# First query cosine term on VectorE, and two of the three gathers issued from ScalarE's DMA queue

## The chip, the cores and the metric

The kernel runs on all 8 cores of one Trainium2 chip, one program on each, with different data. The time of a run is the device time of the slowest core, in microseconds. Before the change the median of three runs is 124.91 us (124.57 to 125.17).

## The reference

One transformer block on x of shape (4, 1024, 128): `x + attention(layernorm(x))`, then `x + mlp(layernorm(x))`.

```python
qkv = x @ c_attn_w.T + c_attn_b            # 16 heads of 8 elements
q_lat, k_lat, v_lat = q @ q2l_w.T + q2l_b, k @ kv2l_w.T + kv2l_b, v @ kv2l_w.T + kv2l_b   # 32 latents a head
q_lat = q_lat * cos + rotate_half(q_lat) * sin      # the same for k_lat
q_for_k = q_lat @ wqk_w.T + wqk_b
att = softmax(causal(q_for_k @ k_lat.T * 32 ** -0.5))
y = (att @ v_lat) @ l2o_w.T + l2o_b
y = y @ cproj_w.T + cproj_b
```

The MLP is three layers 128 to 512 to 512 to 128 whose weights are +1 or -1, with relu times 2 between them and a scale after each.

## The kernel before

Two cores share one of the four sequences. Each holds all 1024 keys and its own 512 queries. The 16 heads are worked in four groups (0 to 3) of four heads, so that 4 heads x 32 latents fill 128 partitions. The kernel is hand-scheduled: a sorted list `STEPS` is made from due times (`schedule()`), and each engine's block walks the same list and emits its part of each step in that order. Engines run their own streams in order and meet only at semaphores. The change alters neither the due times nor the order of the list.

The steps that matter here, in the order of the list:

- `('A', operand, n, kind)`: group 0's latents, which are made directly from the normalised x. `operand` is q or k, `n` the half of the tokens, `kind` 0 the cosine term and 1 the sine term. TensorE makes the latents (L789 for k, L786 for q), and the term is (latent + bias) x table. VectorE does this in one instruction straight from PSUM (L1338 for q, L1347 for k). A step that is in `FIRST_ON_POOL` goes another way: ScalarE copies latent + bias from PSUM to SBUF (L1137) and GpSimd multiplies it there by the table (L696). With kind 1 VectorE adds the two q terms (L1344); for k, n=0, VectorE makes the sum in 16 bits (L1354) and GpSimd in 32 bits (L721).
- `('K', 0, n)`: the high and low 16-bit parts of k. The low part of n=0 is GpSimd's (L744), and its 32-bit sum for n=1 is also GpSimd's (L726). ScalarE makes the high part of n=1 (L1175).
- `('W', 0, n)` and `('Q', 0, n)`: the product with `wqk` (TensorE L900), its high part (ScalarE L1189) and low part (VectorE L1379).
- `('J', n)`: TensorE projects q and k of all groups; ScalarE keeps high parts and the whole q (L1146, L1149, L1151), VectorE and GpSimd the low parts (L1369, L738), all in `qk_parts`.
- `('U', 0)`: the values of the first half, copied out by ScalarE (L1167).
- `('H', n)`: matmuls on zeros whose results nobody reads (L776), between the real ones.
- `('G',)`: the gathers. For each of groups 1, 2 and 3 two DMAs of 192 KB (L576) copy the group's 32 rows of `qk_parts` into `in_parts[g]`, from which TensorE makes that group's latents (L855). They wait for the low parts of both halves.
- `('N',)`: four late loads from HBM (L618 to L621), issued by SyncE.
- `('B', g, half, k)`: scores for the row maxima (TensorE L914, L924, L927, L935), reduced by VectorE (L1385). `('R', ...)` and `('M', ...)` finish the maxima: VectorE L1393, a transpose on TensorE (L942), a copy on ScalarE (L1200), and a small DMA by SyncE (L583).
- `('L', g, part, kind)`: the latents of groups 1 to 3 (TensorE L855, then ScalarE L1128 or VectorE L1315, L1319).

Before scores can be made, the parts of q and k are stacked by DMA (`stack_q` L567, `stack_k` L562); `wait_stacks` makes TensorE wait for them. SyncE issues most of these, in the order of the list: for half 1 of group 0 two of k high, one of k low, two of q high, one of q low, and behind them the gathers.

```python
elif what == "G":                                     # on ScalarE, L1138
    gather(act, [g for g in range(DIRECT, NG) if g in GATHER_ON_ACT])
elif step[0] == "G":                                  # on SyncE, L644
    gather(sp, [g for g in range(DIRECT, NG) if g not in GATHER_ON_ACT])
```

Of the kernel before, what the change touches and what calls it, by code (L numbers as in the profile page):

```python
# [89 lines left out]
def max_jobs(half):  # L90
# [9 lines left out]
    for i in range(half * TPH, (half + 1) * TPH):  # L100
# [54 lines left out]
GATHER_ON_ACT = ()  # L155
SHIFT_ON_ACT = ((2, 0),)
Z_ON_POOL = False
FIRST_ON_POOL = (('q', 0, 0),)
PARTS_ON_PE = False
Q_LO_ON_PE = False  # L160
D_AT = (-7.278, -6.274)
# [2 lines left out]
def schedule():  # L164
# [75 lines left out]
    for g in range(1, NG):  # L240
        here = steps.index(("W", g, 0)) + 1
        while here < len(steps) and steps[here][0] in "SVB" and steps[here][:2] != ("B", g) and here - steps.index(("W", g, 0)) < Q_LAG:
# [5 lines left out]
STEPS = schedule()  # L248
COS_FIRST, SIN_FIRST = ({step[1:3]: n for n, step in enumerate(s for s in STEPS if s[0] == "A" and s[3] == kind and s[1:] not in FIRST_ON_POOL)}
                        for kind in range(2))  # L250
FIRST_POOL = {step[1:]: n for n, step in enumerate(s for s in STEPS if s[0] == "A" and s[1:] in FIRST_ON_POOL)}

# [71 lines left out]
def build(nc, d):  # L324
    with ExitStack() as ctx:
# [243 lines left out]
        def gather(eng, groups):  # L569

            if groups:
                eng.wait_ge(k_lo_part, CHUNKS)
                eng.wait_ge(q_lo_part, CHUNKS)
            for g in groups:
                for half in range(2):
                    eng.dma_start(in_parts[g][half * 2 * L:(half + 1) * 2 * L, :],  # L576
                                  qk_parts[g * L:(g + 1) * L, :, :]).then_inc(gathered[g], DMA)
# [27 lines left out]
        def _(sp):  # L605
# [17 lines left out]
            for step in STEPS:  # L623
# [20 lines left out]
                elif step[0] == "G":  # L644
                    gather(sp, [g for g in range(DIRECT, NG) if g not in GATHER_ON_ACT])
                elif step[0] == "N":
# [450 lines left out]
        def _(act):  # L1097
# [20 lines left out]
            for step in STEPS:  # L1118
# [19 lines left out]
                elif what == "G":  # L1138
                    gather(act, [g for g in range(DIRECT, NG) if g in GATHER_ON_ACT])
                elif what == "Z":  # L1140
# [453 lines left out]
```

## Time and profile before

| | |
|---|---|
| median of three runs | 124.91 us |
| the profiled execution, device time | 125.18 us |
| span of its slowest core (core 1) | 123.1 us |
| spans of the eight cores | 121.3 to 123.1 us |
| TensorE busy | 109.7 us, 89% |
| VectorE busy | 92.0 us, 75% |
| ScalarE busy | 68.8 us, 56% |
| GpSimd busy | 49.2 us, 40% |

The spans leave about 2.1 us of the device time outside the first and last instruction. Busy shares are means over stages with different limits, so they are read by stage. All rows below are of core 1 unless their group says otherwise.

### The profile page before, as it was taken

Reading aid. Unit: us, or ns where it says so; the run is one execution under the profiler, and the core shown is the slowest. Engines: PE = TensorE matmul, PEld = TensorE weight load, DVE = VectorE, ACT = ScalarE, POOL = GpSimd, SP = SyncE. Lnnn points to the kernel's source line nnn. Section 1 sums busy time; section 2 is a strip of 40 time slices with the busy share of each in tenths; the row PEclk is TensorE's granted clock in tenths of the full one; section 3 lists DMA queues with packets and bytes.
Section 4 is the critical chain, followed back from the end, with each engine's and each line's share of the span. In section 5 each row is a group of like instructions: output and inputs, shape, how many; then the busy total and the mean of one; then the engine's idle time right before and its main releaser. Section 6 shows DMA issues by size and latency. Waiting matters only on the chain.

```text
span 123.1 us, 3108 instructions; the slowest of 8 cores (121.3 to 123.1 us)
## 1 busy us (share of the span) xinstructions
PE 109.7 (89%) x1168; PEld 69.8 (57%) x1168; DVE 92.0 (75%) x222; ACT 68.8 (56%) x148; POOL 49.2 (40%) x58
## 2 busy tenths in 40 slices
PE   5999768685979699999999999999999999888990
PEld 4785444532226464557555656666655686676880
DVE  1686598896899979999699859997873534367751
ACT  1222316711624599966597847746677988525340
POOL 2341743400799868998940000198000094010000
PEclk9999999998599999999999999999999999999998
DMA  3889422538795515134233000000000000000101
GB/s 91 175 224 262 152 88 77 168 80 191 147 239 196 185 63 171 45 128 148 81 105 106 1 0 5 3 1 5 0 1 6 1 3 5 0 5 0 43 0 43
DMA packets 8976, 9.98 MB, mean 81 GB/s; under 512 B 1057, under 2 KB 7521, under 8 KB 8961
## 3 DMA queue, kind: packets, MB, share of 16 engines
q1 hardware_dynamic: 7754, 8.97, 25.9%
q10 hardware_dynamic: 1208, 0.82, 2.3%
q8 instruction: 9, 0.15, 0.5%
q14 instruction: 5, 0.04, 0.1%
HBM read 3.61 MB, written 0.26 MB: 31 GB/s over the span
## 4 chain that ended last, share of the span: by engine, by line
PE 79%; DVE 8%; ACT 6%; issue 4%; POOL 1%; DVEq 0%; POOLq 0%
PE bank L984 14%; PE bank L964 14%; PE bank L914 9%; PE bank L1060 6%; PE bank L772 4%; DVE partial L1385 4%; PE bank L855 4%; PE bank L961 3%; PE bank L927 3%; PE bank L789 3%; PE bank L924 3%; PE bank L903 2%; PE bank L992 2%; PE bank L1090 1%; PE bank L942 1%
## 5 line engine op out<-in xcount | busy, mean ns | idle before, releaser
L1385 DVE TENSOR_REDUCE partial<-bank 128x1 f32<-128x512 f32 (+2 forms) x72 | 44.7, 683 | 5.4 <-PE bank L914 4.5
L1211 ACT ACTIVATE probs<-bank 128x512 f32<-128x512 f32 (+2 forms) x80 | 40.2, 564 | 13.1 <-PE bank L964 12.6
L964 PE MATMUL bank<-qs_all,ks_all 97*128 97x256 f16 (+3 forms) x192 | 26.5, 246 | 0.0
L914 PE MATMUL bank<-ks_all,qs_all 96*128 96x256 f16 (+1 forms) x64 | 18.0, 341 | 2.1 <-issue 1.2
L984 PE MATMUL bank<-probs,vg 128*9 128x256 f32 (+3 forms) x384 | 19.0, 327 | 0.0
L964 PEld LDWEIGHTS bank<-qs_all,ks_all 97*128 97x128 f16 x192 | 15.0, 97 | 6.3 <-issue 1.7
L984 PEld LDWEIGHTS bank<-probs,vg 128*9 128x9 f32 x384 | 8.1, 90 | 8.5 <-issue 3.0
L716 POOL TENSOR_TENSOR rope<-rope 128x512 f32<-128x512 f32 x9 | 11.4, 1268 | 2.9 <-DVE rope L1319 1.9
L914 PEld LDWEIGHTS bank<-ks_all,qs_all 96*128 96x128 f16 x64 | 5.7, 98 | 7.1 <-issue 1.8
L732 POOL TENSOR_SCALAR probs<-probs 128x256 f32<-128x256 f32 x4 | 3.4, 845 | 15.2 <-ACT probs L1211 15.2
L666 POOL TENSOR_TENSOR rstd<-rstd,power 128x2 f32<-128x2 f32 x6 | 4.2, 705 | 12.9 <-DVE rstd L1264 12.8
L744 POOL TENSOR_TENSOR klat_lo<-rope,klat_hi 128x512 f16<-128x512 f32 x7 | 8.0, 1154 | 1.6 <-ACT klat_hi L1175 1.6
L961 PE MATMUL bank<-pack_masks 128*128 128x128 bf16 (+1 forms) x36 | 8.6, 239 | 0.0
L855 PE MATMUL bank<-in_parts,lat_w 128*128 128x512 f16 x18 | 7.5, 436 | 0.7 <-DVE partial L1385 0.7
L754 POOL TENSOR_SCALAR w<-pack_bits,flip 128x512 f16<-128x512 uint8 x4 | 3.0, 768 | 12.6 <-DVE s_use L1436 12.6
L1060 PE MATMUL bank<-x_keys,w 128*128 128x256 f16 x64 | 7.3, 272 | 0.0
L709 POOL TENSOR_TENSOR rope<-rope,cos_sin 128x512 f32<-128x512 f32 x3 | 3.8, 1268 | 7.6 <-ACT rope L1128 7.6
L772 PE MATMUL bank<-warm 128*128 128x256 f32 x14 | 5.5, 577 | 1.5 <-DVE warm L1268 1.5
L1060 PEld LDWEIGHTS bank<-x_keys,w 128*128 128x128 f16 x64 | 6.2, 98 | 0.9 <-issue 0.2
L1175 ACT ACTIVATE klat_hi<-rope 128x512 f16<-128x512 f32 x7 | 4.5, 642 | 3.8 <-POOL rope L716 2.4
L1128 ACT ACTIVATE rope<-bank,pack_turn 128x512 f32<-128x512 f32 x7 | 4.9, 704 | 2.4 <-PE bank L855 2.4
L1200 ACT ACTIVATE max_t<-bank 4x256 f16<-4x256 f32 x8 | 2.9, 364 | 5.7 <-PE bank L942 5.7
(132 smaller groups left out, 179.7 us busy)
## 6 DMA issues: line engine op xcount, KB each, us to landing
ks_all<-klat_hi SPq DMA_DIRECT2D x14, 128.0 KB, 2.3
in_parts<-qk_parts SPq DMA_DIRECT2D x6, 192.0 KB, 4.1
cos_sin<-in_cos_sin SPq DMA_DIRECT2D x2, 512.0 KB, 6.4
ks_all<-klat_lo SPq DMA_DIRECT2D x8, 128.0 KB, 2.3
qs_all<-qlat_hi SPq DMA_DIRECT2D x6, 128.0 KB, 2.4
pack_bits<-in_bits SPq DMA_DIRECT2D x1, 448.0 KB, 5.4
x_keys<-in_x_keys SPq DMA_DIRECT2D x3, 128.0 KB, 3.9
qs_all<-qlat_lo SPq DMA_DIRECT2D x3, 128.0 KB, 2.3
```

The lines of the kernel that those rows point to most:

```text
L716: nc.gpsimd.tensor_tensor(a[:, :], a[:, :], b[:, :], ALU.add).then_inc(added_pool, 1)
L744: nc.gpsimd.tensor_tensor(k_lo[g % 2][:, cols], source[:, :], k_hi[g % 2][:, cols], ALU.subtract).then_inc(klo_kept[g][chunk], 1)
L772: nc.tensor.matmul(bank[to][:, 0:BANK // 2], warm[:, 0:2 * P].bitcast(F32), warm[:, :].bitcast(F32), start=True, stop=True)
L855: last = nc.tensor.matmul(job[:, :], lat_w[:, w, :], in_parts[g][:, cols], start=True, stop=True)
L914: last = nc.tensor.matmul(job[:, h * w:(h + 1) * w], qs[g][0:PARTS, h0 + h, i * P:(i + 1) * P], ks[g][0:PARTS, h0 + h, k0:k0 + w], start=T ...
L961: nc.tensor.matmul(to[:, :, diagonal:diagonal + OWN], eye16[:, :], mask_s[:, 0:heads, :], start=True, stop=True, skip_group_check=True)
L964: last = nc.tensor.matmul(to[:, h, :], ks[g][0:SHIFT_ROW + 1, e * heads + h, j * P:(j + 1) * P], qs[g][0:SHIFT_ROW + 1, e * heads + h, q0: ...
L984: last = nc.tensor.matmul(bank[Y_BANK][h * L:h * L + HD + 1, q0 - half * HALF:q0 - half * HALF + n], vg[:, j, g * HG + h, :], probs[UNIT_N ...
L1060: last = nc.tensor.matmul(bank[L1_BANKS[m][group]][:, at:at + HALF], w1[:, e, f * P:(f + 1) * P], (h1_hi, h1_lo)[s][:, e, :], start=e == 0 ...
L1128: nc.scalar.activation(rope[g % 2][part][kind][:, :], job[:, :], ACT.Identity, bias=latent_bias(g, 2 * (operand == "k") + kind)).then_inc( ...
L1211: nc.scalar.activation(probs[unit % RING][:, e * heads:(e + 1) * heads, 0:n], bank[S_BANKS[m % len(S_BANKS)]][:, 0:heads * n].rearrange("p ...
L1385: nc.vector.tensor_reduce(partial[:, g, h0:h0 + heads, half, slot:slot + 1].rearrange("p h o -> p (h o)"), job[:, 0:heads * w].rearrange(" ...
```

## The change

```diff
-GATHER_ON_ACT = ()
+GATHER_ON_ACT = (2, 3)
 SHIFT_ON_ACT = ((2, 0),)
 Z_ON_POOL = False
-FIRST_ON_POOL = (('q', 0, 0),)
+FIRST_ON_POOL = ()
```

With `FIRST_ON_POOL` empty, the step `('A', 'q', 0, 0)` loses ScalarE's copy L1137 and GpSimd's multiply L696. VectorE makes the term itself with one more L1338, ahead of the one for the sine term. With `GATHER_ON_ACT` = (2, 3), SyncE issues two gather DMAs (group 1) instead of six, and goes on to the late loads. ScalarE issues the other four, in its stream at the step `('G',)`, which lies between the copy of the first values (L1167) and the first copy of maxima (L1200). It waits for the same two semaphores first. Nothing else moves.

## Rows read from the trace of the kernel before

**Rows 1.** Span and mean granted TensorE clock of the slowest core.

```profile
core 1: 123.1 us, clock 0.982
```

**Rows 2.** Busy time by stage: span, then PE, PEld, DVE, ACT, POOL, clock, DMA.

```profile
23.20:44.00 20.80, 16.51 (x121) 8.50 (x122) 18.66 (x36) 8.11 (x16) 11.63 (x10) 0.92 0.66 170
44.00:90.00 46.00, 45.97 (x604) 27.76 (x606) 40.16 (x78) 33.92 (x73) 23.38 (x25) 1.00 0.16 54
```

**Rows 3.** Chain that ended last, from 16.7 us: start, length, what.

```profile
16.76 1.41 DVE rope L1347 x2
...
19.60 0.63 ACT klat_hi L1175
...
23.26 0.39 PE bank L914 x2
```

**Rows 4.** Timeline from 12.9 us: start, length, engine, line, what [idle before, releaser].

```profile
12.98 1.78 POOL L721 TENSOR_TENSOR rope<-rope 128x512 f32<-128x512 f32 x1 [3.23 <-DVE rope L1347]
...
13.55 0.48 DVE L1338 SCALAR_TENSOR_TENSOR rope<-bank,first_b,cos_sin 128x256 f32<-128x256 f32 x1
...
14.40 1.45 PE L789 MATMUL bank<-xt,first_w 128*128 128x512 f32 x3
14.71 0.72 POOL L696 TENSOR_TENSOR rope<-rope,cos_sin 128x256 f32<-128x256 f32 x1
...
15.40 1.15 POOL L744 TENSOR_TENSOR klat_lo<-rope,klat_hi 128x512 f16<-128x512 f32 x1
15.47 1.36 DVE L1344 TENSOR_TENSOR rope<-rope 128x256 f32<-128x256 f32 x1 [1.45 <-POOL rope L696]
...
16.98 0.67 PE L900 MATMUL bank<-rope,pack_turn 128*128 128x256 f32 x2 [1.12 <-DVE rope L1344]
```

**Rows 5.** Timeline near 19 us: the same additions and terms for the second half.

```profile
18.64 0.48 DVE L1379 SCALAR_TENSOR_TENSOR qlat_lo<-bank,pack_turn,qlat_hi 128x256 f16<-128x256 f32 x1
...
19.04 0.48 DVE L1338 SCALAR_TENSOR_TENSOR rope<-bank,first_b,cos_sin 128x256 f32<-128x256 f32 x1
...
19.62 0.42 DVE L1344 TENSOR_TENSOR rope<-rope 128x256 f32<-128x256 f32 x1
```

**Rows 6.** Timeline of SyncE's DMA issues: start, length, line, what.

```profile
23.36 0.59 SPq L567 DMA_DIRECT2D qs_all<-qlat_lo  x1
```

**Rows 7.** Line L576: issue ns min/median/max, then us from issue to landing.

```profile
L576 SPq DMA_DIRECT2D in_parts<-qk_parts x6: 584/636/2595, 24.1 to 29.3; - x6
...
DMA to landing us min/median/max: 3.3/4.1/5.2
```

**Rows 8.** DMA from 22 to 24 us: the last q-low stack, size and us to landing.

```profile
qs_all<-qlat_lo SPq DMA_DIRECT2D x1, 64.0 KB, 4.8
```

**Rows 9.** DMA queue of instructions, 24 to 27 us: packets, MB, share of 16 engines' time.

```profile
q8 instruction: 1, 0.02, 5.5%
```

**Rows 10.** Core 4: the same queue over 24 to 27 us, and its gather issues.

```profile
q8 instruction: 1, 0.02, 3.6%
...
L576 SPq DMA_DIRECT2D in_parts<-qk_parts x6: 600/632/1732, 23.8 to 28.2; - x6
```

**Rows 11.** Timeline from 24 to 31.2 us.

```profile
28.35 0.59 PE L914 MATMUL bank<-ks_all,qs_all 96*128 96x512 f16 x2 [1.19 <-issue]
...
29.20 0.37 ACT L1200 ACTIVATE max_t<-bank 4x256 f16<-4x256 f32 x1 [4.02 <-PE bank L942]
...
30.11 1.01 PE L855 MATMUL bank<-in_parts,lat_w 128*128 128x512 f16 x2 [0.73 <-DVE partial L1385]
...
30.78 0.69 ACT L1128 ACTIVATE rope<-bank,pack_turn 128x512 f32<-128x512 f32 x1 [1.21 <-PE bank L855]
...
31.16 0.75 DVE L1315 SCALAR_TENSOR_TENSOR rope<-bank,pack_turn,cos_sin 128x512 f32<-128x512 f32 x1 [0.51 <-PE bank L855]
```

**Rows 12.** Busy time from 27 us (columns as Rows 2), then queue q1 from 28 to 29 us.

```profile
27.00:28.00 1.00, 0.17 (x1) 0.00 (x0) 0.61 (x3) 0.00 (x0) 0.00 (x0) 1.00 0.08 15
...
q1 hardware_dynamic: 63, 0.18, 92.6%
```

## The prediction

> **What bounds the kernel now.** I began with the spans by core: core 1 is the slowest [rows 1], and its span of 123.1 us is what I follow. The busy time by stage tells where a saved microsecond can survive. From 44 to 90 us TensorE is busy 45.97 of 46.00 us, so a start that is earlier by x moves this whole stage by x and no edit inside it is made here. From 23.2 to 44 us VectorE is busiest with 18.66 of 20.80 us [rows 2]. Before 23.2 us no engine is full, and the chain of waits is the view to read. From 16.76 us it runs VectorE L1347, GpSimd L726, ScalarE L1175 and ScalarE's following copies up to TensorE at 23.26 [rows 3]. The reader should see that L1347 has nothing to wait for on TensorE, since L789 had ended at 15.85; it stands behind VectorE's own addition L1344, which ran from 15.47 to 16.83 [rows 4].
>
> **The cosine term.** Now: after ScalarE's copy L1137, L696 on GpSimd 14.71 to 15.43 (it stood behind L721, which ended at 14.76), then VectorE's addition at 15.47 after 1.45 us of idleness put down to L696. After: one more L1338 on VectorE. The existing one starts at 13.55; in the second half such an operation and the next L1338 start 0.40 us apart, and the addition starts 0.58 us after the start of the last L1338 [rows 4, 5]. So cosine 13.55, sine about 13.95, addition about 14.55 instead of 15.47. The 0.40 us added to VectorE lies inside its 1.45 us of idleness; without that cover it would cost 0.40 us. TensorE makes the cosine latents before the sine latents that L1338 reads at 13.55, so nothing new is waited for.
>
> The length of the addition matters more than its start. It took 1.36 us at 15.47, but 0.42 us at 19.62 [rows 4, 5]. At 15.47 GpSimd's L744 was under way (15.40 to 16.55), and the addition ended 0.28 us after it, so the two excluded each other and the later one waited. After the change the addition starts at 14.55 while L721 still runs to 14.76. It then either goes next and ends at 14.76 + 0.28 = 15.04, or GpSimd's L744, which now follows L721 directly (14.71 to 15.86), goes first and the addition ends at 15.86 + 0.28 = 16.14. In the old row the operation that asked first ran first; here the addition asks at 14.55, before L744's 14.71. I take 15.04, and keep 16.14 as a rival. The Trainium skill (SBUF — State Buffer, "SBUF: two separate sides") says that GpSimd and a VectorE operation with two SBUF inputs lock each other out for a whole instruction, whichever starts first; the trace agrees with 1.36 against 0.42 us, and by this rule too L744 is not yet started when the addition asks.
>
> From 15.04: VectorE makes k's cosine term at once (its latents were full after the first half of L789, about 14.9) and the sine term when L789 ends, 15.85, so at about 15.95 and until 16.70, where it ended at 18.16. GpSimd's L726 and then L1175 come 1.46 us earlier. TensorE's L900 waited for the addition until 16.98 with 1.12 us idle; now L789's end at 15.85 is the bound, so 15.90: 1.08 us earlier [rows 3, 4]. TensorE's later pieces (the q latents, the two projections, L900 again) follow it almost without idleness, and ScalarE's last copies ahead of 23.26 need both. The second half's q addition, at 19.62 now [rows 5], gains about 1.2. The smaller shift decides: about 1.1 to 1.2 us at 23.26. In the other order it is 16.83 - 16.14 = 0.69 us. Term one: -1.15 us, bounds -0.65 and -1.45.
>
> **What is late next.** TensorE's L914 at 28.35 comes after 1.19 us of idleness [rows 11]. The code makes it wait for the stacks of half 1, and the last of these, q low, was issued at 23.36 and took 4.8 us [rows 6, 8], landing at 28.16. The second gather (issued at 24.1 + 0.7 = 24.8) is the one whose issue took 2595 ns, to 27.4; it landed after 5.2 us, at 30.0 [rows 7]; L855 starts at 30.11 on it, and VectorE, the bound here, stood idle 0.51 us for it [rows 11]. Both delays have one origin: one instruction packet took 5.5% of 16 engines' 3 us = 2.6 us on one DMA engine; on core 4 it was 3.6%, 1.7 us, and there the longest issue was 1732 ns [rows 9, 10]. The packet comes at the same place of TensorE's program, so it moves with it and this cost stays: 0 us. Its length may change by -1.0 to +1.0 us, as it differs between cores 1 and 4 by 0.9.
>
> **The gathers.** SyncE loses four issues of about 0.62 us. What stood behind them are the late loads and a small DMA of maxima; by the code their first readers are the scores of attention itself, the folding and the MLP, all later than any row here, so nothing is gained: 0. The gathers of group 1 were first on SyncE already and their issues do not move relative to the rest.
> ScalarE gains four issues, 4 x 0.62 = 2.5 us, from the end of L1167 at 25.18 to 27.7. It was idle from there until 29.20, and the operation that matters, L1128, starts at 30.78 [rows 11]. Cover 4.02 us, so cost 0; if each issue were held like the long one it would be (2.6 - 0.6) = 2.0 us more, up to 29.7, which delays the maxima (L1200, not urgent) by 0.5 us and L1128 not at all.
> The price is in the DMA engines. Groups 2 and 3 were issued at 27.4 and later, behind group 1 in one queue; now they come from 25.2 in another. From 27 to 28 us the DMA engines were 8% busy, so most of this fits in time that was free. But the one engine under the instruction packet is free only at about 27.0, and there q low, both gathers of group 1 and up to 16 new packets are pending. A gather packet costs 0.926 x 16 / 63 = 0.235 us of an engine [rows 12]; 64 rows over 16 engines are 4 packets a gather, 0.94 us. If new packets never go ahead of the old ones, the cost is 0; if all 16 do, 3.8 us. In between, the order of arrival speaks for the old ones (q low and the first gather before the new ones, only the second gather behind), so I take a little under half of one gather's 0.94: +0.4 us. The trace has no case of the two queues with large transfers at once. The Trainium skill (DMA: Bandwidth & Descriptors, "Issuing engines are not separate DMA queues") says that transfers of SyncE and ScalarE run on the same 16 DMA engines and interleave, and a second issuer saves only issuing time; it speaks against this half of the change, which is the slower rival below.
>
> **Sum.** -1.15 + 0.4 = -0.75 us. On the profiled execution: 125.18 - 0.75 = 124.4, which lies 0.27 over the median; against the median 124.91 - 0.75 = **124.15 us**. The head's order is the same on all cores, so whichever is slowest gains.
>
> **Rivals.**
> - GpSimd's L744 goes ahead of the addition. Back-to-back instructions of GpSimd leave it hardly a gap (14.71 starts before 14.76), which speaks for it; that the addition asks first speaks against. The head gains 0.69: 124.91 - 0.69 + 0.4 = 124.6. Chance 0.25.
> - Slower: the gathers of groups 2 and 3 hold up q low and group 1 on the loaded DMA engine. The place is L914 and L855, at 28.35 and 30.11. With two gathers ahead, 8 x 0.235 = 1.9 us, and with the head's gain 124.91 - 1.15 + 1.9 = 125.7. It decides from five packets ahead on (1.15 us). Against it: the free time at 27 to 28 us and the order of arrival. For it: that engine is late already, and VectorE has no slack there. Chance 0.16.
> - The head's gain is lost by 28 us: the q low stack lands when the instruction packet ends, and if that packet does not move with TensorE or grows by about 1 us, L914 stays where it was: 124.9, no change. Chance 0.12. This is also the case in which the change does in the head what it says and nothing comes of it.
> - ScalarE's issues are held beyond 30.8 us because SyncE issues its late loads at the same time (alternating, eight issues of 0.6 to 1.1 us from 27.4 on, to about 33): L1128 1 us late, 124.9 - 1.15 + 1.0 = 124.8. Chance 0.05.
>
> **Chances.** The forecast, with the head at -1.15 and the DMA cost between -0.4 and +0.9, has 0.42. About 0.5% (0.62 us) is what a measurement of this kernel can tell from no change: faster is below 124.29, slower above 125.53. Faster: three quarters of the forecast and two fifths of the L744 case (DMA cost near zero, packet shorter), with a little of the rest, 0.46. Slower: most of the DMA rival and a rest for what I don't see, 0.17. Same: 0.37. The range goes from a head of -1.45 with no DMA cost and a packet 0.3 us shorter (123.2) to the DMA rival (125.7). The likeliest case alone spans 123.4 to 124.7.
>
> **What would show it.** In the profile after: no L1137 and no L696; four L1338 instead of three, the first two of them from 13.55 on; L1344 near 14.55 that ends by 15.1 (or 16.1); L900 at 15.9 (or 16.3); L1175 at 18.1 (or 18.9); L914 at 22.1 (or 22.6) in place of 23.26. ScalarE's queue shows four L576 from about 24.0, together 2.5 us. The gather of group 1 should land at 28.8 to 29.2; if its time to landing exceeds 5.2 us and L855 keeps its place at 30.1 or later, the DMA rival holds. VectorE's idleness ahead of L1385 and L1315 (1.10 and 0.51 us now) is the measure of it. The forecast is wrong if L914 moves by 1 us and the end of the span does not.

## The result and the profile after

The changed kernel takes 125.63 us, the median of 13 runs (125.03 to 126.31); the kernel before takes 125.08 us, the median of as many runs on the same chip. The ratio is 1.0062, with a 95% interval from 1.0040 to 1.0083: 0.6% slower, where 0.6% faster was forecast. 124.91 x 1.0062 is 125.7, the figure of the slower rival.

The profiled execution took 125.23 us. From the page of its slowest core: engines, shares of the chain that ended last, and the group of L855 (busy us, mean ns; then idle before, releaser).

```profile
PE 110.0 (89%) x1168; PEld 70.1 (57%) x1168; DVE 91.5 (74%) x223; ACT 68.5 (56%) x147; POOL 48.6 (39%) x57
...
PE 75%; DVE 7%; ACT 5%; DMA 5%; issue 3%; POOL 2%; SPq 1%; DVEq 0%; POOLq 0%
...
L855 PE MATMUL bank<-in_parts,lat_w 128*128 128x512 f16 x18 | 7.7, 449 | 2.2 <-DMA in_parts<-qk_parts 2.2
```

The engines do the same work as before. What is new is the last line: TensorE waits 2.2 us for a gather. Spans and granted clocks of some cores after:

```profile
core 1: 122.8 us, clock 1.000
...
core 5: 123.2 us, clock 0.972
...
core 7: 123.4 us, clock 0.972
```

Only core 1 was below 0.99 before, at 0.982 [rows 1]; now six cores are at 0.972 to 0.986. Core 1 is the one to compare line by line, since it stood in [rows 3 to 11] and ran after the change at full clock. Its first half of k starts (L1354) at 13.46 us where it started at 12.94, so 0.52 us is to be taken off each time below before it is held against the old rows. Timeline of core 1 after, head (start, length, engine, line, what):

```profile
13.49 1.78 POOL L721 TENSOR_TENSOR rope<-rope 128x512 f32<-128x512 f32 x1 [4.32 <-DVE rope L1347]
14.06 0.87 DVE L1338 SCALAR_TENSOR_TENSOR rope<-bank,first_b,cos_sin 128x256 f32<-128x256 f32 x2
...
15.04 0.52 DVE L1344 TENSOR_TENSOR rope<-rope 128x256 f32<-128x256 f32 x1
15.42 1.16 POOL L744 TENSOR_TENSOR klat_lo<-rope,klat_hi 128x512 f16<-128x512 f32 x1
15.62 1.61 DVE L1347 SCALAR_TENSOR_TENSOR rope<-bank,first_b,cos_sin 128x512 f32<-128x512 f32 x2
16.21 0.59 PE L900 MATMUL bank<-rope,pack_turn 128*128 128x256 f32 x2
...
18.68 0.63 ACT L1175 ACTIVATE klat_hi<-rope 128x512 f16<-128x512 f32 x1 [1.36 <-POOL rope L726]
...
22.35 0.39 PE L914 MATMUL bank<-ks_all,qs_all 96*128 96x256 f16 x2 [0.93 <-ACT rope L1151]
```

On the old scale the addition runs from 14.52 to 15.04 (forecast 14.55 to 15.04), L900 starts at 15.69 (15.9), L1175 at 18.16 (18.1) and L914 at 21.83 (22.1) in place of 23.26. VectorE's addition went ahead of GpSimd's L744, which is shown from 15.42, 0.15 us after L721's end, and ended 1.02 us behind the addition. The head's half works as it was drawn. Then the same core's gathers:

```profile
23.15 1.28 SPq L576 DMA_DIRECT2D in_parts<-qk_parts  x2
23.73 3.37 ACTq L576 DMA_DIRECT2D in_parts<-qk_parts  x4
...
24.79 1.47 PE L776 MATMUL bank<-warm 128*128 128x512 bf16 x6
...
27.51 0.59 PE L914 MATMUL bank<-ks_all,qs_all 96*128 96x512 f16 x2 [1.25 <-issue]
...
28.36 0.37 ACT L1200 ACTIVATE max_t<-bank 4x256 f16<-4x256 f32 x1 [4.09 <-PE bank L942]
...
30.01 0.59 PE L855 MATMUL bank<-in_parts,lat_w 128*128 128x512 f16 x2 [1.47 <-DMA in_parts<-qk_parts]
```

Without any shift of scale, L914 moved from 28.35 to 27.51, but L855 only from 30.11 to 30.01 [rows 11]. SyncE's gathers of group 1 were issued about a microsecond sooner than before [rows 7] and neither was held, and yet L855 waits 1.47 us for them. The line L576 on the slowest core (issue ns min/median/max, first to last start; then us to landing):

```profile
L576 ACTq DMA_DIRECT2D in_parts<-qk_parts x4: 609/916/1466, 22.7 to 25.5; - x4
L576 SPq DMA_DIRECT2D in_parts<-qk_parts x2: 642/1352/2061, 22.1 to 22.8; - x2
...
DMA to landing us min/median/max: 4.2/5.2/7.6
```

Its median to landing is 5.2 us, where the longest was 5.2 before [rows 7]. In the chain that ended last on that core (start, length, what) the second gather of group 1 is the longest piece of all:

```profile
22.10 0.64 SPq L576
22.79 6.38 DMA in_parts<-qk_parts
...
29.30 1.01 PE bank L855 x2
```

A table by stretch sums it up. For each core of one profiled execution the starts of five operations are read from the timeline; each figure is the mean of eight cores, in us. "Packet" is the time that the instruction queue took on one DMA engine between 21 and 28 us (its share of 16 engines times 16 x 7 us).

| | L1354 to L776 | L776 to L914 (96x512) | L776 to L855 | L855 to first L964 | L964 to end | packet |
|---|---|---|---|---|---|---|
| before | 12.76 | 1.97 | 3.77 | 11.26 | 81.58 | 1.86 |
| after | 11.35 | 2.22 | 5.26 | 11.70 | 81.55 | 1.71 |
| after less before | -1.41 | | +1.49 | +0.44 | -0.03 | |

-1.41 + 1.49 + 0.44 - 0.03 = +0.49 us; the runs say 125.08 x 0.0062 = +0.78 us. The +0.44 is the clock: the stretch from L855 took 11.21 and 11.22 us on the two cores whose clock stayed at 1.000, 11.50 to 11.60 on those at 0.982 to 0.986, and 12.36 and 12.64 on cores 5 and 7 at 0.972. The two cores that kept the full clock had the shortest idleness just ahead of L855, 1.13 and 1.47 us; on the other six it was 1.98 to 2.57 us. Core 7 by stretches (columns as [rows 2]):

```profile
28.00:29.00 1.00, 0.00 (x0) 0.00 (x0) 0.34 (x1) 0.00 (x0) 0.00 (x0) 0.89 1.13 224
29.00:30.00 1.00, 0.70 (x2) 0.36 (x3) 0.00 (x0) 0.03 (x1) 0.00 (x0) 0.50 0.97 186
...
34.00:35.00 1.00, 1.00 (x3) 0.44 (x3) 1.00 (x3) 0.00 (x0) 1.00 (x2) 0.50 0.03 11
35.00:36.00 1.00, 1.00 (x5) 0.20 (x2) 0.46 (x1) 0.16 (x1) 0.86 (x2) 0.69 0.00 0
```

TensorE does nothing for the 2.23 us before L855, the granted clock falls to 0.50 (1.2 of 2.4 GHz) as that idleness ends, and it stays there until past 35 us, in a stretch where TensorE is full at that clock from 30 us on.

### The profile page after: what moved, and what is told of

It is laid out like the page before. It is cut to its first block, busy times and chain, and to the rows that moved or that the text cites. A ratio compares the mean times of both kernels' runs of the same rounds, so it can differ in the third digit from the quotient of the medians.

```text
span 123.4 us, 3107 instructions; the slowest of 8 cores (121.6 to 123.4 us)
## 1 busy us (share of the span) xinstructions
PE 110.0 (89%) x1168; PEld 70.1 (57%) x1168; DVE 91.5 (74%) x223; ACT 68.5 (56%) x147; POOL 48.6 (39%) x57
## 4 chain that ended last, share of the span: by engine, by line
PE 75%; DVE 7%; ACT 5%; DMA 5%; issue 3%; POOL 2%; SPq 1%; DVEq 0%; POOLq 0%
PE bank L984 14%; PE bank L964 14%; PE bank L914 9%; PE bank L1060 6%; DMA in_parts<-qk_parts 5%; PE bank L772 4%; PE bank L855 4%; PE bank L961 3%; PE bank L927 3%; PE bank L903 3%; PE bank L924 2%; DVE rope L1347 2%; PE bank L992 2%; PE bank L1090 1%; DVE partial L1385 1%
## 5 line engine op out<-in xcount | busy, mean ns | idle before, releaser
L964 PE MATMUL bank<-qs_all,ks_all 97*128 97x256 f16 (+3 forms) x192 | 26.5, 246 | 0.0
L914 PE MATMUL bank<-ks_all,qs_all 96*128 96x256 f16 (+1 forms) x64 | 18.6, 351 | 1.8 <-ACT rope L1151 0.9
L964 PEld LDWEIGHTS bank<-qs_all,ks_all 97*128 97x128 f16 x192 | 15.0, 97 | 6.3 <-issue 1.7
L914 PEld LDWEIGHTS bank<-ks_all,qs_all 96*128 96x128 f16 x64 | 6.0, 99 | 7.1 <-DVE partial L1385 2.0
L855 PE MATMUL bank<-in_parts,lat_w 128*128 128x512 f16 x18 | 7.7, 449 | 2.2 <-DMA in_parts<-qk_parts 2.2
L744 POOL TENSOR_TENSOR klat_lo<-rope,klat_hi 128x512 f16<-128x512 f32 x7 | 8.1, 1158 | 1.7 <-ACT klat_hi L1175 1.6
L1128 ACT ACTIVATE rope<-bank,pack_turn 128x512 f32<-128x512 f32 x7 | 4.9, 703 | 3.9 <-PE bank L855 3.9
L1175 ACT ACTIVATE klat_hi<-rope 128x512 f16<-128x512 f32 x7 | 4.5, 642 | 3.6 <-POOL rope L716 2.3
L772 PE MATMUL bank<-warm 128*128 128x256 f32 x14 | 5.0, 529 | 1.5 <-DVE warm L1268 1.5
L1319 DVE SCALAR_TENSOR_TENSOR rope<-bank,pack_turn,cos_sin 128x512 f32<-128x512 f32 x8 | 5.9, 744 | 0.2
```

Of the source, the lines that this page charges most:

```text
L744: nc.gpsimd.tensor_tensor(k_lo[g % 2][:, cols], source[:, :], k_hi[g % 2][:, cols], ALU.subtract).then_inc(klo_kept[g][chunk], 1)
L772: nc.tensor.matmul(bank[to][:, 0:BANK // 2], warm[:, 0:2 * P].bitcast(F32), warm[:, :].bitcast(F32), start=True, stop=True)
L855: last = nc.tensor.matmul(job[:, :], lat_w[:, w, :], in_parts[g][:, cols], start=True, stop=True)
L914: last = nc.tensor.matmul(job[:, h * w:(h + 1) * w], qs[g][0:PARTS, h0 + h, i * P:(i + 1) * P], ks[g][0:PARTS, h0 + h, k0:k0 + w], start=T ...
L964: last = nc.tensor.matmul(to[:, h, :], ks[g][0:SHIFT_ROW + 1, e * heads + h, j * P:(j + 1) * P], qs[g][0:SHIFT_ROW + 1, e * heads + h, q0: ...
L1319: nc.vector.scalar_tensor_tensor(out=to[:, :], in0=job[:, :], scalar=latent_bias(g, w), in1=cos_sin[:, kind, cols], op0=ALU.add, op1=ALU.m ...
```

## The experiments

The questions: does each half do what was thought when alone; is it the bytes, the number or the place of ScalarE's gathers that delays group 1; what is the clock worth; and can the instruction packet be moved out of the way? The kernels were run in three groups, each beside runs of the kernel before on its own chip, and only ratios to those are compared across groups. Medians of before: 125.21 us (head alone, gathers alone, eight small matmuls, one urgent gather), 125.94 us (a sixteenth of the bytes, group 3 alone, the clock again, the packet earlier), 125.16 us (one foreign gather, four microseconds later, the packet later). A gather of group 2 or 3 in ScalarE's queue is called foreign below.

**The head alone**

```diff
-GATHER_ON_ACT = (2, 3)
+GATHER_ON_ACT = ()
```

> Only the cosine term is changed; all six gathers are SyncE's again. Theory (the head gains about 1.4 us, and the new gathers' packets on the DMA engines are what took it back): group 1's second gather lands 4.4 to 5 us after its issue as before, L855 about 3.8 us after the start of the dummy matmuls L776, granted clock back near 1.0 on most cores; 123.6 to 123.9 us, 1.2 to 1.4 us below the kernel before. Rival (the earlier head only waits longer for the same DMA landings): L855 at its old time, 124.9 to 125.3.

Measured: 123.73 us, ratio 0.9909 (0.9874 to 0.9945). Clocks 0.999 to 1.000 on all cores. The slowest core:

```profile
15.00 0.52 DVE L1344 TENSOR_TENSOR rope<-rope 128x256 f32<-128x256 f32 x1
...
23.19 4.97 SPq L576 DMA_DIRECT2D in_parts<-qk_parts  x6
...
24.74 1.47 PE L776 MATMUL bank<-warm 128*128 128x512 bf16 x6
...
28.11 0.39 PE L855 MATMUL bank<-in_parts,lat_w 128*128 128x512 f16 x1
```

L776 to L855 is 3.37 us here and 3.52 in the mean of the cores. The change of the head is worth 0.9%, 125.21 x 0.0091 = 1.14 us. By the stretches of the table above it is -1.28 up to L776 (11.48), -0.25 from there to L855 (L914 comes after 1.76), 0 up to L964 (11.26) and +0.21 behind it (81.79).

**The gathers alone**

```diff
-FIRST_ON_POOL = ()
+FIRST_ON_POOL = (('q', 0, 0),)
```

> Only the gathers are moved; the cosine term is made by ScalarE and GpSimd as before. Theory: group 1's second gather lands 6 us or more after its issue, L855 5.2 us after L776 instead of 3.8, and the longer idleness of TensorE brings the clock to its lower level for longer; 126.3 to 127.2 us. Rival (the late landing comes from the shifted head, not from the queue): 124.9 to 125.3 us.

Measured: 127.35 us, ratio 1.0173 (1.0136 to 1.0209). L1354 to L776 is 12.76 us as before; L776 to L855 is 5.29, L855 to L964 12.00: +1.52 and +0.74, together 2.26 us, and the runs say 125.21 x 0.0173 = 2.17 us, a little over the forecast. The two halves add up: 1.0173 x 0.9909 = 1.0081, against 1.0062 measured for both. The queue move is the whole loss. It also brings SyncE's late loads forward, to about 25 us where they began at 29.6 (core 0, after and before); whether these are what delays group 1 is settled by the kernel with ScalarE's gathers four microseconds later.

**The clock kept up by eight small matmuls**

```diff
+if step == ('L', 1, 0, 0):
+    for _ in range(8):
+        nc.tensor.matmul(job[:, :], warm[:, 0:P], warm[:, :], start=True, stop=True)
```

They stand ahead of TensorE's wait for the first gather.

> The changed kernel with eight matmuls on zeros (128x512) put on TensorE while it waits for group 1's gather, so that its idleness ahead of L855 is nearly filled. Theory (the lower clock after that idleness costs something of its own): mean clock 1.00 on nearly all cores, the stretch from L855 to the first L964 11.2 us on all cores instead of 11.2 to 12.6, and 0.4 to 0.9 us less than the changed kernel, 124.8 to 125.2. Rival (VectorE bounds that stretch, so the clock costs nothing): 125.6.

Measured: 125.68 us, ratio 1.0036 (1.0011 to 1.0061). Clocks 0.996 to 1.000, and L855 to L964 is 11.21 us, so the clock came back. The time mostly did not: L776 to L855 grew from 5.26 to 5.47 us and L964 to the end from 81.55 to 82.08 us. On core 6 (timeline):

```profile
54.07 0.55 SPq L562 DMA_DIRECT2D ks_all<-klat_lo  x1
...
58.17 0.38 PE L917 MATMUL bank<-ks_all,qs_all 96*128 96x512 f16 x1 [0.91 <-DMA ks_all<-klat_lo]
```

That stack took 4.0 us to land, with an instruction packet on the DMA engines at 55.1 us. On four cores it took 3.6 to 4.0 us with a packet beside it, on the others 2.2. The eight matmuls are 16 instructions more in TensorE's program (a weight load with each), so the packets come at other places. The experiment mixed two things, and as a price of the clock it is inconclusive; it was repeated below.

**Only group 1's second gather on ScalarE**

```diff
-GATHER_ON_ACT = (2, 3)
+GATHER_ON_ACT = ((1, 1),)
-def gather(eng, groups):
+def gather(eng, pieces):
...
-for g in groups:
-    for half in range(2):
+for g, half in pieces:
```

SyncE issues the other five.

> The changed head; of the gathers only the second half of group 1 is ScalarE's, the first on its queue, the other five are SyncE's. Theory (what makes group 1 late is that its second gather is the one whose issue SyncE holds while an instruction packet occupies one DMA engine): issued on the other queue it isn't held, lands about 1.5 us earlier, and L855 comes about 3 us after L776 or less; 122.4 to 123.3 us. Rival (both gathers' packets wait for the same late DMA engine, whichever queue they are in): as with the head alone, 123.6 to 123.9.

Measured: 123.32 us, ratio 0.9851 (0.9826 to 0.9876), clocks 1.000 on all cores. Core 1, timeline and then the line of the gathers (as L576 above):

```profile
22.22 4.93 SPq L575 DMA_DIRECT2D in_parts<-qk_parts  x5
22.79 0.67 ACTq L575 DMA_DIRECT2D in_parts<-qk_parts  x1
...
26.92 0.10 PEld L854 LDWEIGHTS bank<-in_parts,lat_w 128*128 128x128 f16 x1 [0.52 <-DVE partial L1384]
```

```profile
L575 SPq DMA_DIRECT2D in_parts<-qk_parts x5: 587/642/2001, 22.2 to 26.2; - x5
L575 ACTq DMA_DIRECT2D in_parts<-qk_parts x1: 665/665/665, 22.8 to 22.8; - x1
```

The urgent transfer is issued in 665 ns while SyncE's longest took 2001 ns. This beats the kernels before and after. Against the head alone the gain is less sure: L776 to L855 is 3.37 against 3.52 us, but L855 to L964 is 11.54 against 11.26, and the two sums, 14.91 and 14.78, don't favour it. The weight load of L855 (L854 here) is released by VectorE's reduction on this core and no longer by a gather. The gather itself landed 3.8 to 4.0 us after its issue on six cores, on which SyncE's next issue was held for about 2 us; on cores 0 and 3, where that issue took 0.60 us, it landed after 5.0 and 4.9 us. So it did well where SyncE's next gather came late.

**ScalarE's four gathers, a sixteenth of the bytes**

```diff
+n = (T + NQ) // 16 if g in GATHER_ON_ACT else T + NQ
...
-qk_parts[g * L:(g + 1) * L, :, :]).then_inc(gathered[g], DMA)
+qk_parts[g * L:(g + 1) * L, :, 0:n]).then_inc(gathered[g], DMA)
...
+for g in GATHER_ON_ACT:
+    nc.gpsimd.memset(in_parts[g][:, :], 0.0).then_inc(pool_set, 1)
```

> The changed kernel, but each of ScalarE's four gathers copies a sixteenth of its columns (the rest of groups 2 and 3's input stays zero, so most of their attention is left out); the issues stay where they are. Theory (the new gathers' packets take turns with group 1's on the DMA engines): without their bytes L855 comes 3.3 to 3.7 us after L776 instead of 5.3, and the time is that of the head alone, 123.5 to 124.0 us. Rival (two engines issuing DMAs at once hold each other up, whatever the size): L855 5.2 us after L776, 125.4 to 125.8 us.

Measured: 124.33 us, ratio 0.9883 (0.9834 to 0.9931). L776 to L855 is 4.13 us in the mean (3.46 to 4.57), and the packets were the longer kind in this execution, 2.06 us. L855 to L964 is 11.25. Four issues from the same queue at the same place, but few bytes: most of the delay is gone, 1.13 of 1.74 us, so it is mainly the transfers and not the issuing. The group 3 kernel below ran on the same chip with the whole delay, and its ratio is 1.0014.

**Only group 3 on ScalarE**

```diff
-GATHER_ON_ACT = (2, 3)
+GATHER_ON_ACT = (3,)
```

> The changed kernel with the gathers of group 3 alone on ScalarE's queue; group 2's are SyncE's, behind group 1's. Theory (the delay grows with the bytes that go ahead of group 1's second gather): two gathers in place of four, and still one issued before it: L855 4.3 to 4.8 us after L776, between 3.5 and 5.3; 124.2 to 124.9 us. Rival (a second issuer costs the whole delay): 5.3 us, 125.4 to 125.8.

Measured: 126.16 us, ratio 1.0014 (0.9981 to 1.0047), and L776 to L855 is 5.41 us, L855 to L964 11.84: the full delay, where half was expected. Core 0 has the order of the issues. ScalarE issued its two at 22.8 and 23.5 us, and SyncE issued group 1's at 22.3 and 23.0: one foreign gather before group 1's second, one 0.5 us behind it.

```profile
22.34 3.74 SPq L576 DMA_DIRECT2D in_parts<-qk_parts  x4
22.84 1.41 ACTq L576 DMA_DIRECT2D in_parts<-qk_parts  x2
```

In the changed kernel the first two stand at the same places (23.4 and 24.1 against 23.6 us); two are enough for all of the delay.

**One foreign gather**

```diff
-GATHER_ON_ACT = (2, 3)
+GATHER_ON_ACT = ((3, 0),)
```

The gathers are named by pieces as in the kernel with one urgent gather on ScalarE.

> The changed head; ScalarE's queue carries one gather alone, the first half of group 3, at the same place; the other five are SyncE's. Theory (each gather of another group that is issued before group 1's second one delays it by the time of one gather, about 1 us): one in place of the two that were early both in the changed kernel and with group 3 alone, so L855 4.3 to 4.6 us after L776, against 3.5 and 5.3; 124.2 to 124.8 us. Rival (any gather in the second queue costs the whole): 5.3 us, 125.6.

Measured: 124.44 us, ratio 0.9921 (0.9883 to 0.9959). L776 to L855 is 3.92 us, clocks 1.000. So one foreign gather costs 3.92 - 3.52 = 0.40 us and two or more 5.26 to 5.41 less 3.52, 1.74 to 1.89. The forecast of 4.3 to 4.6 assumed half; the price is not linear.

Here too the foreign gather is issued 0.1 to 0.2 us before group 1's second. What the group 3 kernel adds is the one that is issued 0.5 to 0.6 us behind it. In the mean of eight cores group 1's second gather lands 4.27 us after its issue with the head alone, 4.70 with the foreign one ahead, and 6.19 with the one behind as well. So the dearer of the two is the later one. In the same queue a follower as close does no such harm: in the kernel with the packet earlier, SyncE issues its third gather 0.64 us behind the second, and the second lands after 3.7 to 3.9 us.

The issues show where each landed, on core 0 (issue start, plus time to landing, gives landing):

| us | first of group 1 | second of group 1 | next two of groups 2, 3 | fourth landing |
|---|---|---|---|---|
| head alone | SyncE 22.5 + 3.5 | SyncE 23.1 + 4.4 = 27.5 | SyncE, 28.2 and 29.0 | 29.0 |
| changed kernel | SyncE 22.9 + 4.3 | SyncE 23.6 + 6.0 = 29.6 | ScalarE, 27.5 and 29.3 | 29.6 |

From the first issue it takes 6.6 us in one and 6.7 in the other until four gathers are there. Up to there the DMA engines deliver the same; the second queue changed who comes second and who comes fourth. All six are there after 8.5 and 9.6 us; in the changed kernel SyncE's late loads are issued among them.

**ScalarE's gathers four microseconds later**

```diff
-elif what == "G":
-    gather(act, [g for g in range(DIRECT, NG) if g in GATHER_ON_ACT])
...
+if (g, half) == (0, 0):
+    gather(act, GATHER_ON_ACT)
```

They come after ScalarE's copy of the first maxima (L1200).

> The changed kernel with ScalarE's four gathers issued after its first copy of maxima (L1200) and not at their place before it. Theory (order of arrival is the cause): group 1's second gather lands 4.4 us after its issue again and L855 comes 3.5 to 3.8 us after L776; but ScalarE's first copy of latents L1128 now stands behind four issues, 1 to 2 us late, and gives most of it back: 124.3 to 125.3 us. Rival (what costs is the second queue, not the order): L855 5.2 us after L776.

Measured: 127.05 us, ratio 1.0134 (1.0076 to 1.0192). L776 to L855 is 3.40 us: foreign gathers that are issued 3.5 us or more behind group 1's second cost it nothing, though they are in the second queue. SyncE's late loads begin at 24.3 us here (cores 0 and 7), sooner than in the changed kernel, so they are not what delays group 1 there. But L855 to L964 is 14.62. Core 7:

```profile
27.59 4.23 ACTq L576 DMA_DIRECT2D in_parts<-qk_parts  x4
27.84 0.39 PE L855 MATMUL bank<-in_parts,lat_w 128*128 128x512 f16 x1
...
31.94 1.27 ACT L1128 ACTIVATE rope<-bank,pack_turn 128x512 f32<-128x512 f32 x2 [4.04 <-issue]
32.69 1.03 PE L914 MATMUL bank<-ks_all,qs_all 96*128 96x512 f16 x2 [3.26 <-ACT rope L1128]
...
33.33 1.29 DVE L1385 TENSOR_REDUCE partial<-bank 128x1 f32<-128x512 f32 x2 [2.97 <-PE bank L914]
```

ScalarE's own work stands behind its issues: L1128 starts 4.1 us after L855 instead of 0.67 [rows 11], where the forecast had it 1 to 2 us late. TensorE and VectorE wait some 3 us each, and the clock falls again (0.957 to 0.986). Group 1 gains by the later place, and ScalarE's own work loses more.

**The clock again, with a program of nearly the same length**

```diff
+if step == ('L', 1, 0, 0):
+    for _ in range(2):
+        nc.tensor.matmul(job[:, :], xt[1][:, 0:P], xt[1][:, :], start=True, stop=True)
...
-warm_up(WARM_AT[step[1]][1], WARM_BANKS[step[1]])
+for _ in range(WARM_AT[step[1]][1] // 3):
+    nc.tensor.matmul(bank[WARM_BANKS[step[1]]][:, :], xt[1][:, 0:P], xt[1][:, :], start=True, stop=True)
```

> As the eight matmuls ahead of L855, but with two long fp32 matmuls there and two in place of L776's six, so that TensorE's program is only four instructions longer in all and not sixteen. Theory (the lower clock costs about 0.4 us, and the earlier version lost that to an instruction packet that its sixteen extra instructions moved onto group 2's k stacks): L855 to the first L964 11.2 us on all cores, from there to the end no more than 81.7 us, 125.0 to 125.4 us. Rival (the clock costs nothing): 125.6 to 125.8.

Measured: 125.62 us, ratio 0.9979 (0.9953 to 1.0004). L855 to L964 is 11.21 us on all cores, and L964 to the end 81.58, as in the kernel before. The stretch of core 0 in which core 7 of the changed kernel had 0.50:

```profile
30.00:31.00 1.00, 0.78 (x4) 0.34 (x4) 0.15 (x1) 0.32 (x1) 0.00 (x0) 1.00 1.19 261
```

From L855 to L964 the mean over cores gains 11.70 - 11.21 = 0.49 us against the changed kernel, the two worst cores 1.15 and 1.43, and it is the slowest core that counts. The ratio is 0.8% under the changed kernel's 1.0062 and the intervals don't meet, but the two were measured on different chips. On this kernel's own chip ran the group 3 kernel, with the same wait and a clock of 0.972 to 0.986: 126.16 - 125.62 = 0.54 us, with intervals that overlap (1.0014 and 0.9979). The fallen clock is a real cost of the wait, about 0.5 us; that it is more is not shown.

**The instruction packet moved earlier**

```diff
-GATHER_ON_ACT = (2, 3)
+GATHER_ON_ACT = ()
...
-warm_up(WARM_UP[0], cols=WARM_COLS)
+warm_up(WARM_UP[0] - 4, cols=WARM_COLS)
+for _ in range(32):
+    nc.tensor.matmul(bank[WARM_BANK][:, 0:32], warm[:, 0:P], warm[:, 0:32], start=True, stop=True)
```

> The head alone, with 32 short matmuls on zeros among the first ones (and two long ones fewer), which nothing waits for: they only put TensorE's later instructions further back in its program, so that the instruction packet at 22 to 24 us is fetched earlier, before the last stacks of group 0 are issued. Theory (that packet sets when q low and group 1's second gather land): L914 1.5 us after L776 instead of 1.8, L855 3.0 instead of 3.5, no issue of SyncE above 1.3 us there, 0.3 to 0.6 us less than the head alone: 123.2 to 123.5. Rival (they land by their own queue): 123.7 as the head alone.

Measured: 126.88 us, ratio 1.0075 (1.0032 to 1.0119), where a little faster than the head alone was expected. The packet did move: its start went from 22.3 to 24.7 us with the head alone to 19.5 to 20.3 us on seven cores and 22.3 on core 0. Core 6, timeline, then DMA from 18 to 22 us (queue: packets, MB, share of 16 engines' time):

```profile
19.23 3.88 SPq L562 DMA_DIRECT2D ks_all<-klat_hi  x2
23.15 0.60 SPq L562 DMA_DIRECT2D ks_all<-klat_lo  x1
```

```profile
q8 instruction: 1, 0.02, 4.4%
...
ks_all<-klat_hi SPq DMA_DIRECT2D x2, 128.0 KB, 4.9
```

4.4% of 16 engines' 4 us is 2.8 us. Two issues that take 1.18 us together elsewhere took 3.88, the stacks behind them were all late, and L776 to L855 is 4.72 us. L914 comes 1.76 us after L776, as with the head alone, where 1.5 was forecast. The 0.40 us that the end behind L964 grew by (82.19 against 81.79) has not been followed up. The price of a packet is set by what it meets: here it met the stacks that everything waits for.

**The packet moved later**

The kernel with one urgent gather on ScalarE, with four wider matmuls in place of seven in the warm-up, 12 instructions fewer:

```diff
-warm = sb("warm", [P, BANK], BF16)
+warm = sb("warm", [P, 2 * BANK], BF16)
...
-for _ in range(-(-matmuls * BANK // cols)):
-    nc.tensor.matmul(bank[to][:, 0:BANK // 2], warm[:, 0:2 * P].bitcast(F32), warm[:, :].bitcast(F32), start=True, stop=True)
+for n in (BANK,) * 3 + (BANK // 2,):
+    nc.tensor.matmul(bank[to][:, 0:n], warm[:, 0:2 * P].bitcast(F32), warm[:, 0:2 * n].bitcast(F32), start=True, stop=True)
...
-warm_up(WARM_UP[1], cols=WARM_COLS)
```

> The best version so far (changed head, group 1's second gather alone on ScalarE's queue), with the first matmuls on zeros made wider and three fewer, so that TensorE's program is twelve instructions shorter there and the instruction packet at 22 to 24 us comes 0.5 to 0.8 us later. Theory (place of the packet sets the landings): q low has partly landed before it, L914 1.5 to 1.9 us after L776 in place of 2.1; 0.1 to 0.4 us less than that version's ratio to the kernel before (0.985): 0.982 to 0.984. Rival (a later packet meets the gathers instead): L855 later, 0.985 or more.

Measured: 123.71 us, ratio 0.9901 (0.9872 to 0.9930). L776 to L914 is 1.89 us instead of 2.09, L776 to L855 3.36 as without the edit: nothing is gained. The packet hardly moved: it starts 1.1 us before L776 in the mean of the cores, and 0.9 us before it without the edit. So the run doesn't tell what a later packet would do.

## Why the prediction was wrong

- **The cosine term** was right in its mechanism and its order: the addition went next, ended 0.29 us after L721 (15.56 against 15.27), and took 0.52 us. The rival in which L744 goes first did not occur on any core, in the kernel after or with the head alone. The stretch up to L776 gained 1.41 us, near the far bound of -1.45, and 1.28 with the head alone, whose runs say 1.14 us in all: the -1.15 of the sum. By the Trainium skill (SBUF — State Buffer, "SBUF: two separate sides") whichever of two such instructions starts first keeps the other out until it has ended; the trace agrees, as the addition ended 0.29 us after L721.
- **What is late next** held as far as the packet goes: it moved with TensorE's program, 1.71 us in the mean where it was 1.86, and L776 to L914 grew by 0.25 us. With the head alone it shrank by 0.21 us. That cost of 0 was right within 0.25 us. The reading of it was too narrow: with the packet moved earlier, its price depended on which DMAs it met, and two issues of 1.18 us took 3.88.
- **SyncE's side and ScalarE's cover** held. Nobody waited for the late loads. The sum had no term for their coming some 4 us sooner and sharing the DMA engines with the gathers; the kernel with ScalarE's gathers issued later shows that this costs group 1 nothing (3.40 us). ScalarE's issues ended at 27.1 on core 1 and 26.7 on core 7, ahead of L1200 and L1128.

**The step that failed** is "the order of arrival speaks for the old ones (q low and the first gather before the new ones, only the second gather behind)", with its +0.4 us. The term measured 1.49 us against before and 5.26 - 3.52 = 1.74 against the head alone. It failed in two ways. The start of ScalarE's issues was set at the end of L1167, 25.18 us. In the trace they begin about 0.06 us after that copy's start, on each of the eight cores. Core 7 after:

```profile
22.61 0.60 ACT L1167 ACTIVATE vg<-bank 128x512 f32<-128x512 f32 x1 [0.86 <-PE bank L835]
22.67 3.99 ACTq L576 DMA_DIRECT2D in_parts<-qk_parts  x4
```

The first new gather was thus issued at 22.67, ahead of SyncE's second at 22.79 us, and the second new one at 23.4 close behind it. On core 1 before the change:

```profile
24.58 0.60 ACT L1167 ACTIVATE vg<-bank 128x512 f32<-128x512 f32 x1 [0.86 <-PE bank L835]
```

The copy ended behind SyncE's second gather issue of 24.8 us, but it started ahead of it.

That is the smaller part. The order of arrival itself gave less protection than it was trusted with: the gather that was issued ahead costs 0.40 us, and the one that was issued 0.5 to 0.6 us behind brings the rest, up to 1.74 to 1.89 us. A sixteenth of the bytes gives most of it back, and so does issuing them 4 us later. The slower rival had set "two gathers ahead, 8 x 0.235 = 1.9 us"; 1.5 to 1.9 us is what the runs show, but with one ahead and one behind.

The cover was misjudged too. The prediction relied on DMA engines that were 8% busy from 27 to 28 us [rows 12]. Core 1 after, by stretches (columns as [rows 2]):

```profile
25.00:26.00 1.00, 1.00 (x6) 0.39 (x4) 1.00 (x3) 0.00 (x0) 0.00 (x0) 1.00 0.92 201
26.00:27.00 1.00, 0.26 (x2) 0.00 (x0) 0.71 (x3) 0.00 (x0) 0.00 (x0) 1.00 0.97 291
27.00:28.00 1.00, 0.49 (x3) 0.27 (x4) 0.07 (x1) 0.00 (x0) 0.00 (x0) 1.00 1.11 229
```

The last column but one is the DMA engines' share: not one late engine but all of them are full from 25 us on, with group 1's second gather among the others. So both the forecast's and the rival's picture of packets that queue on one late engine fall short.

- **A missing term: the clock.** The sum had none. TensorE's longer idleness ahead of L855 lowered the granted clock on six cores, +0.44 us in the mean and 1.1 to 1.4 on cores 5 and 7. The hint stood in the rows: core 1 had 0.982 before [rows 1], 0.92 in the stretch with L855 [rows 2], with TensorE idle for 1.19 us ahead of L914 and 0.73 ahead of L855 [rows 11].
- **The rivals.** The slower one (chance 0.16) happened, with its place (L855) and its time. That its 125.7 us was met is in part luck: it had 1.9 us for the wait, which grew by 1.49, and nothing for the clock, which cost 0.44. At the other place it named, L914, the loss is small: 2.22 us after L776, against 1.97 before and 1.76 with the head alone. The rival in which the head's gain is lost by 28 us is refuted by the head alone, and that in which ScalarE's issues are held beyond 30.8 us by their end at 27.1. The Trainium skill (DMA: Bandwidth & Descriptors, "Issuing engines are not separate DMA queues") says that the two engines' transfers interleave on the same DMA engines; the landings above agree, four gathers in 6.6 and 6.7 us. It was cited beside the slower rival, and it deserved the main place.

Left open: why a foreign gather behind group 1's second costs more than one ahead of it, how far behind it has to be to cost nothing (0.5 us costs, 3.5 us does not), and whether one urgent gather on ScalarE is faster than the head alone by more than the measurement can tell.

## What to carry to other kernels

When transfers are moved to a second queue, ask first what they will overtake: the transfers that are needed last should stay behind those needed first, in the same queue, and if one is to leave it, let it be the urgent one, which here did no harm. Find the start of each issue from what the issuing engine waits for and not from the end of the operation ahead of it. A new wait of TensorE of some 2 us cost its own length and, on six of eight cores, the lower clock behind it, so a sum needs a term for each.

## What the runs showed of the hardware

- A DMA issue of ScalarE began 0.06 us after the start of a 0.60 us activation that stands ahead of it in program order (22.67 and 22.61). In the kernel with two long matmuls ahead of L855 the activation came late on core 7 (25.05 us) and the issue with it (25.11), though SyncE's gathers, which wait for the same semaphores, had begun at 23.93. Activations that stand behind issues wait for them: 4.04 us for four in the kernel with the late gathers.
- One instruction packet holds a queue's issue for about as long as it lasts: 2.6 us beside an issue of 2595 ns on core 1 and 1.7 beside 1732 ns on core 4 before the change [rows 7, 9, 10], 2.8 us beside 3.88 us for two issues when it was moved. Before the change the shortest packet, 0.9 us on core 3, goes with the shortest L776 to L855, 3.05 us, and the longest, 2.7 us on core 1, with the longest, 4.41. With sixteen instructions more in TensorE's program, another one stood beside the stack of 54.07 us, which took 4.0 us to land.
- TensorE's granted clock was 0.50 from 30 to 33 us on core 1 before, and from 29 to 35 us on core 7 after a longer idleness, though TensorE was then full or nearly so.
